# Second cross-attention with two banks each for turned probabilities and weighted values, and without warm-up products between its pairs

### What does this kernel compute?

```python
x = x + tanh(g_xattn[0]) * xattn_0(layernorm(x), ctx)        # 16 heads of 64
x = x + tanh(g_ffn[0])   * local_transformer(layernorm(x))   # 6 layers
x = x + tanh(g_xattn[1]) * xattn_1(layernorm(x), ctx, ctx)   # 16 heads of 8: the stage of this change
x = x + tanh(g_ffn[1])   * experts(layernorm(x))             # 8 experts, top 2

def xattn_1(q, k, v):            # 128 queries, 77 keys, D_MODEL 128, HEADS 16, D_K 8
    qh, kh, vh = heads(q @ Wq + bq), heads(k @ Wk + bk), heads(v @ Wv + bv)
    attn = softmax(qh @ kh.T / sqrt(D_K), axis=-1)
    return concat(attn @ vh) @ Wo + bo
```

### What does the change do?

In the last block (the second cross-attention) alone, odd groups use bank QK + 1 in place of PT for the turned probabilities and bank T in place of PV for the weighted values; even groups keep PT and PV. The two waits for the group before become waits for the group before that, and are left out for the first two groups. The product with zeros ahead of each product of scores is gone. `SECOND_PLAN` gets listed numbers, and so another order on each of the three engines.

```diff
 WARM = {"start": 9, "keys": 6, "drain": 2, "first_norm": 8, "residual": 2, "norm": 3, "gelu": 2, "second_norm": 11,
-        "second_queries": 1, "second": 1, "expert_norm": 7}
+        "second_queries": 1, "expert_norm": 7}
...
 SECOND_PLAN = {
-    "mask": evenly(-10, 1150), "scores": evenly(0, 1150), "transpose_probs": evenly(1400, 1150),
-    "weigh_values": evenly(2770, 1150), "transpose_heads": evenly(4600, 1150), "output": evenly(5250, 1150),
-
-    "exponent": evenly(803, 1150), "copy_probs": evenly(2319, 1150), "copy_heads": evenly(4900, 1150),
-
-    "minimum": evenly(450, 1150), "invert_sums": evenly(3390, 1150), "divide_heads": evenly(3594, 1150),
+    "mask": (-1, 213, 1526, 1996, 3141, 3612, 5152, 5366),
+    "scores": (0, 214, 1527, 1997, 3142, 3613, 5153, 5367),
+    "transpose_probs": (1741, 2211, 3356, 3827, 4939, 5624, 6737, 7420),
+    "weigh_values": (2692, 4083, 4511, 5881, 6309, 6970, 7668, 8329),
+    "exponent": (927, 1347, 2542, 2962, 4157, 4577, 6080, 6820),
+    "copy_probs": (2264, 3382, 3879, 4997, 5420, 6542, 7240, 7900),
+    "minimum": (577, 833, 2103, 2574, 3719, 4189, 5730, 6037),
+    "invert_sums": (3353, 4744, 5172, 6542, 6970, 7631, 8329, 8990),
+    "divide_heads": (3566, 4957, 5955, 6755, 7183, 7844, 9070, 9203),
+    "transpose_heads": evenly(20000, 10), "output": evenly(21000, 10), "copy_heads": evenly(20500, 10),
 }
...
+        def probs_bank(blk, g):
+
+            return (PT, QK + 1)[g % 2] if blk == LAST else PT
+
+        def heads_bank(blk, g):
+
+            return (PV, T)[g % 2] if blk == LAST else PV
...
                     pe.matmul(ps[:, S + g % 2, 0:GH * P], ident16[:], mask16[:], start=True, stop=False)
-                elif blk == LAST:
-                    keep_warm("second", S + g % 2)
...
             def transpose_probs(blk, g):
                 n, keys = G * blk + g, KEYS[blk]
-                if n >= 1:
+                if blk == LAST:
+                    if g >= 2:
+                        pe.wait_ge(pt_sb, n - 1)
+                elif n >= 1:
                     pe.wait_ge(pt_sb, n)
...
-                    tr = pe.transpose(ps[0:keys, PT, h * P:h * P + P], probs[:, n % 2, h, 0:keys], ident)
+                    tr = pe.transpose(ps[0:keys, probs_bank(blk, g), h * P:h * P + P], probs[:, n % 2, h, 0:keys], ident)
...
                 pe.wait_ge(pt_sb, n + 1)
-                if n >= 1:
+                if blk == LAST:
+                    if g >= 2:
+                        pe.wait_ge(o_sb, n - 1)
+                elif n >= 1:
                     pe.wait_ge(o_sb, n)
...
-                    mm = pe.matmul(ps[:, PV, h * width:(h + 1) * width], probs_t[0:keys, n % 2, h, :],
+                    mm = pe.matmul(ps[:, heads_bank(blk, g), h * width:(h + 1) * width], probs_t[0:keys, n % 2, h, :],
                                    source[0:keys, GH * g + h, :], start=True, stop=True)
```

More of the change, by code:

```diff
@@ L772, in copy_probs @@
                     act.wait_ge(pv_ps, n - 1)
-                act.activation(probs_t[0:keys, n % 2].rearrange("p h n -> p (h n)"), ps[0:keys, PT, 0:GH * P], ACT.Copy)\
+                act.activation(probs_t[0:keys, n % 2].rearrange("p h n -> p (h n)"), ps[0:keys, probs_bank(blk, g), 0:GH * P],
+                               ACT.Copy)\
                    .then_inc(pt_sb, 1)
@@ L1003, in minimum, with heads_of @@
                 dve.tensor_reduce(row_min[:, n % 2], found, AX.X, ALU.min).then_inc(mn_sb, 1)
-            def heads_of(blk):
+            def heads_of(blk, g):
                 hd = HC if blk == LAST else HD
-                return hd, ps[:, PV, 0:GH * (hd + 1)].rearrange("p (h d) -> p h d", h=GH)
+                return hd, ps[:, heads_bank(blk, g), 0:GH * (hd + 1)].rearrange("p (h d) -> p h d", h=GH)
             def invert_sums(blk, g):
                 n = G * blk + g
-                hd, heads = heads_of(blk)
+                hd, heads = heads_of(blk, g)
                 dve.wait_ge(pv_ps, n + 1)
```

### What did one profiled run look like?

One profiled execution on the slowest core, in us unless ns is written; L12 is line 12 of the kernel. 1 busy time (PEld: TensorE's weight loads), 2 busy tenths in 40 slices (PEclk: granted clock), 3 DMA queues, 4 the chain that ended last, 5 costly groups with the idle time before them and its releaser, 6 DMA issues.

```text
span 262.7 us, 5187 instructions; the slowest of 8 cores (256.6 to 262.7 us)
## 1 busy us (share of the span) xinstructions
PE 239.5 (91%) x1448; PEld 177.7 (68%) x1457; DVE 155.3 (59%) x527; ACT 161.9 (62%) x543; POOL 89.9 (34%) x111
## 2 busy tenths in 40 slices
PE   8699988998997989997999989998999968988996
PEld 3459844895566755795658855795658834857995
DVE  2013539954799448973599447973499443445333
ACT  2136626985598665995589765995589752652120
POOL 3062008900498005930198005930198000000000
PEclk9756999999999999999999999999999999999999
DMA  6999999993006000060004100060000000000000
GB/s 149 220 283 349 348 321 332 339 338 148 9 1 240 2 0 2 0 242 0 2 2 170 72 0 1 1 242 0 0 5 1 2 0 0 1 4 0 2 0 10
DMA packets 5566, 25.23 MB, mean 96 GB/s; under 512 B 780, under 2 KB 2124, under 8 KB 4770
## 3 DMA queue, kind: packets, MB, share of 16 engines
q1 hardware_dynamic: 5170, 24.31, 27.8%
q10 hardware_dynamic: 368, 0.59, 0.8%
HBM read 24.83 MB, written 0.07 MB: 95 GB/s over the span
## 4 chain that ended last, share of the span: by engine, by line
PE 39%; issue 33%; DVE 15%; POOL 4%; ACT 4%; DMA 3%; DVEq 0%; SPq 0%; POOLq 0%; ACTq 0%
PE ps L650 5%; PE ps L460 5%; PE ps L516 4%; DVE rot_cos L955 3%; DMA wkv_a<-in_wkv_a 3%; PE ps L546 3%; PE ps L660 3%; PE ps L622 3%; DVE rot_sin L968 2%; DVE turned L992 2%; PE ps L482 2%; POOL rstd L850 2%; PE ps L471 2%; PE ps L632 1%; PE ps L528 1%
## 5 line engine op out<-in xcount | busy, mean ns | idle before, releaser
L865 POOL TENSOR_TENSOR rnorm<-sumsq,minus_half 128x4 f32<-128x4 f32 x48 | 49.0, 1022 | 34.6 <-DVE sumsq L975 34.4
L765 ACT ACTIVATE probs<-ps,row_min 128x128 f32<-128x128 f32 (+1 forms) x128 | 38.3, 355 | 3.9 <-DVE row_min L1003 3.8
L850 POOL TENSOR_TENSOR rstd<-safe_var,minus_half 128x1 f32<-128x1 f32 x10 | 5.6, 556 | 94.5 <-DVE safe_var L1047 56.1
L460 PE MATMUL ps<-wqkv,x_shift_t 128*128 128x256 f32 x96 | 30.7, 412 | 3.3 <-DVE rot_cos L955 2.1
L1003 DVE TENSOR_REDUCE row_min<-ps 128x2 f32<-128x256 f32 (+1 forms) x64 | 25.1, 393 | 12.0 <-PE ps L516 9.1
L429 PE MATMUL ps<-warm 128*128 128x512 bf16 x95 | 29.2, 415 | 1.6 <-DVE warm L1130 1.2
L516 PE MATMUL ps<-keys_t,queries_t 128*128 128x256 f32 x96 | 29.3, 387 | 0.0
L858 POOL TENSOR_TENSOR rot_cos<-rot_cos,rot_sin 128x256 f32<-128x256 f32 x36 | 26.9, 749 | 6.2 <-DVE rot_sin L968 5.3
L773 ACT ACTIVATE probs_t<-ps 128x256 f32<-128x256 f32 (+1 forms) x64 | 24.5, 383 | 7.1 <-PE ps L528 6.5
L546 PE MATMUL ps<-values,probs_t 128*128 128x65 f32 x192 | 28.6, 272 | 0.0
L723 ACT ACTIVATE squares<-ps 128x256 f32<-128x256 f32 x48 | 18.6, 387 | 15.5 <-PE ps L460 15.1
(11 more groups left out here) (144 smaller groups left out, 451.4 us busy)
## 6 DMA issues: line engine op xcount, KB each, us to landing
wqkv<-in_wqkv SPq DMA_DIRECT2D x6, 1536.0 KB, 25.4
wqkv<-in_experts SPq DMA_DIRECT2D x8, 768.0 KB, 5.7
wo_w<-in_wo_w SPq DMA_DIRECT2D x6, 853.0 KB, 20.3
w_full<-in_w_full SPq DMA_DIRECT2D x6, 128.0 KB, 25.6
row<-in_row SPq DMA_DIRECT2D x1, 578.0 KB, 10.5
wqo_a<-in_wqo_a SPq DMA_DIRECT2D x1, 512.0 KB, 8.1
const<-in_const SPq DMA_DIRECT2D x1, 268.0 KB, 11.3
w_rest<-in_w_rest SPq DMA_DIRECT2D x1, 258.0 KB
```

Source lines behind the costliest of these rows:

```text
L460: pe.matmul(ps[:, QK + g % 2, 0:2 * GD], x_shift_t[:], wqkv[:, l % SLOTS, 2 * GD * g:2 * GD * (g + 1)], start=True, stop=True).then_inc(qk ...
L765: act.activation(probs[:, n % 2, h, 0:keys], found, ACT.Exp, bias=row_min[:, n % 2, h:h + 1], scale=-1.0).then_inc(p_sb, 1)
L865: pool.tensor_tensor(rnorm[:, m % 2], sumsq[:, m % 2], minus_half[:], ALU.pow).then_inc(rn_sb, 1)
```

### How fast was the old version?

| | before |
|---|---|
| device time, median of 3 runs | 265.37 us (264.04 to 265.98) |
| the profiled execution's own time | 264.51 us |
| its span, slowest of 8 cores (256.6 to 262.7) | 262.7 us |
| PE busy | 239.5 us (91%) |
| DVE, ACT busy | 155.3 us (59%), 161.9 us (62%) |
| granted TensorE clock, mean by core | 0.973 to 0.993 |
| granted TensorE clock, every stretch read from 200 us on | 1.00 (2.4 GHz) |
| second cross-attention, core 6 | 221.75 us (first scores) to 234.06 us (last division) |

### What was expected?

It took PE's 1.28 us round to bound the second cross-attention, with ACT about as tight afterwards. 1.0 + 6.4 + 1.1 + 1.2 made 9.7 us instead of 12.3, hence 265.4 - 2.6 = 262.8 us, within 261.7 to 264.8.

### What happened to the run time?

Faster: a run takes 1.1% less time than it did.

| | before | after |
|---|---|---|
| median, 13 runs each | 266.8 us (263.56 to 276.75) | 262.51 us (261.56 to 275.79) |
| ratio to before | | 0.9894, 95% interval 0.9856 to 0.9932 |
| the profiled execution's own time | 264.51 us | 265.19 us |
| its span, slowest core | 262.7 us | 263.4 us |
| second cross-attention, first scores to last division, all 8 cores | 12.31 to 12.32 us | 9.63 to 9.65 us |

The ratio and its interval leave out disturbed runs, such as the one of 275.79 us, in which the cores of one die ran slower. A gain of 1.06% of 266.8 us is 2.8 us, and the interval reaches from 1.8 to 3.8 us. The two medians of the table, which hold all runs, lie 4.3 us apart and overstate the gain.

A forecast was written before the change was run, and what follows sets the result against it.

The forecast's parts named there:

- The sum: Second cross-attention after the change: four pieces laid out in the new orders, 9.7 us, so 2.6 us less than 12.3.
- 6.4 us of ACT: Second cross-attention: eight pairs at 0.8 us each, 0.43 for the two exponents and 0.37 for the copy.
- 1.1 us of holes on ACT: Second cross-attention: ACT idle about 1.1 us, mostly at the first copy and at groups 6 and 7, whose scores come late.
- a round of PE: Second cross-attention before: period 1.28 us, made of 0.42 to transposes, 0.65 to products with values, 0.21 for zeros.
- a short wait of the transposes for the copy: Second cross-attention before: part of the 0.42 us between scores and transposes is waiting for the single bank; the change removes it.
- that subtraction: Second cross-attention: without the 0.21 us and the bank wait, PE could fall from 1.28 to an estimated 0.9 us a pair.
- nothing behind changes: Behind the second cross-attention: nothing changes, so all 2.6 us should reach the end, 265.4 to 262.8 us.
- counter-case: Second cross-attention: PE's clock falls in idle stretches, about 267.5 us; held unlikely, slower by over 1% given 0.05.

### Why was the prediction right?

**The main cause of the gain.** The second cross-attention became 2.67 us shorter at an unchanged clock (from 12.32 to 9.64 us, on each of eight cores within 0.01 us), and everything behind it took what it took before wherever the clock stayed at 1.00 there (28.64 and 28.65 us). Three parts share the gain. Two banks each alone brought the stage to 11.25 us (-1.07); with the new orders as well, 10.57 (-0.68 more); without the products with zeros, 9.64 (-0.93 more). How it splits depends on the order of the steps: with two banks and the old orders, leaving out the products with zeros took off only 0.41 us at full clock (11.25 to 10.84), and the new orders then 1.20. The new orders and the missing products with zeros help each other.

Both second banks were added together. With the new orders and without products with zeros, one bank for the turned probabilities instead of two cost about 2 us of stage, so this bank is needed; what the second bank for the weighted values gives by itself was not tried.

**The size.** The prediction was 2.6 us less, a ratio of 262.8 / 265.4 = 0.990; the stage gave 2.67 us, and the ratio of 0.9894 stands for 2.8. That the measured 262.51 us also lies near the predicted 262.8 is in part luck: the kernel before had a median of 265.37 us in the 3 runs that the forecast started from, and 266.8 in all 13. The prediction gave a gain below 1% the slightly higher chance (0.51 against 0.44); measured was 1.06%, with an interval from 0.68% to 1.44% that leaves this open.

**The sum.** It said 1.0 us to the first exponent, 6.4 us of ACT, 1.1 us of holes on ACT and 1.2 us from the last copy to the last division, 9.7 in all. In the timeline after, the first exponent starts 0.94 us behind the first scores, ACT is then under way for 7.50 us (226.04 to 233.54), of which it is busy for 6.37, and the last division ends 1.21 us later: 9.65 us. Following the orders through three queues with measured start-to-start times was exact to 0.1 us at this change. The same kind of count was 0.1 to 0.2 us off for the three other kernels with two banks each, and more than half a microsecond too low with one bank for the turned probabilities.

**What set the period before.** The prediction named two parts, 0.21 us for the product with zeros and a short wait of the transposes for the copy, and wrote as if a round of PE were a sum of them. Taking the products with zeros out of the kernel before shortened the period only from 1.28 to 1.20 us, not by 0.21. The trace of the kernel before shows why PE doesn't get all of it back. Core 6, the rows that continue the period shown ahead of the prediction:

```profile
226.69 0.32 DVE L1003 TENSOR_REDUCE row_min<-ps 128x2 f32<-128x154 f32 x1
...
227.90 0.21 PEld L528 LDWEIGHTS ps<-const,probs 128*77 128x77 f32 x2 [0.20 <-ACT probs_t L773]
...
228.76 0.42 PE L516 MATMUL ps<-head_keys_c,q_c 128*128 128x154 f32 x2
```

The scores that start at 226.23 release the minimum (226.69), the minimum releases the exponents (227.05), and the copy stands behind them on ACT (227.48); the transposes wait for its end (227.85) and start at 227.90, and two products with the values and one product with zeros later come the scores of 228.76. This chain spans two periods and holds only one of their two products with zeros; the other runs while PE waits. By that account the period falls by half of 0.21, about 0.1 us a pair. Measured were 0.08 with one bank and 0.41 / 7 = 0.06 with two banks and the old orders, so even half is on the high side. The record of busy time hides this loop: PE reads busy for 4.00 of 4.00 us in the middle of the stage before. The total was right because it was built from the queues and not from that subtraction.

**That nothing behind changes.** Right on cores whose clock stayed at 1.00. Some cores ran the experts at a clock of 0.81, two of eight in one profile of after, none in the other and none in the profile of before; such a core needs about 3 us more. One core of eight in the profile of before fell to 1.2 GHz for about 4 us right behind the stage and lost 0.6 us; none did in the two profiles of after. How often either happens to either kernel isn't settled, so the 0.1 to 0.2 us between 2.67 and 2.8, which lie within the interval in any case, may be their doing.

**The clock.** The prediction held a fall to 1.2 GHz unlikely because PE stayed busy for three quarters of the stage and some 11 products with zeros stood right ahead. The outcome was right, but that reason doesn't hold, and that the clock stayed was in this sense luck. With the products with zeros removed from the kernel before and nothing else done, the same products stood ahead of the stage and PE was busy for 8.49 of its first 10 us on a core still at full clock; yet the clock fell in the stage on all eight cores, with up to 15.45 us of stage, and the kernel was 0.54% slower (interval 0.11% to 0.98%). (Six of its cores also read 0.81 in the experts, so the fall in the stage need not be the whole of this loss.) With two banks and the old orders it fell on five of eight cores. With the new orders and one bank for the turned probabilities it fell on all eight, and the kernel had a median of 267.39 us beside 266.83 for the kernel before, about the 267.5 that the prediction gave its counter-case. The kernel after kept its clock on eight of eight cores in two profiles.

Why it did is not shown. PE's share of busy time in the stage doesn't tell the kernels apart: 8.87 of 9.65 us in the kernel after and 11.15 of 12.31 in the kernel before, which kept the clock, against 10.03 of 10.84 with two banks and the old orders, which lost it on most cores. Among the four kernels without products with zeros in the stage, the kernel after is the one whose PE has no gap from 4 us on (5.65 of 5.65 us, against 6.59 of 6.84 with the old orders and 5.63 of 6.35 with one bank for the turned probabilities); but core 0 kept its clock through the gaps of the old orders. Whether the missing gap kept the clock was not tried by itself. The Trainium skill, page "TensorE: Matmul & The Clock Gate", section "Part 1: The HAM clock gate", gives the gate on TensorE's clock two levels, 1.2 GHz when idle and 2.4 GHz under sustained work. The levels agree with the stretches at 0.50 and 1.00 here; idleness ahead of a fall doesn't, since core 5 with two banks and the old orders fell after 4 us in which PE was recorded busy for 3.44.

### What carries over to other kernels?

Where engines hand short pieces round, look for the loop of waits, not for the full engine: here a second buffer took 1.07 us off the stage, and a new order 0.68 or 1.20 us more, depending on what else stood in the queue. Work that seems only to keep the clock up can't be judged by its own time: its removal was worth 0.93 us in the dense order and made the kernel with one bank and the old orders slower, so try it together with the denser order and read the clock on all cores. Judge such changes by the length of their stage on all cores, since the cores' starts into it varied by 6 us.

### What was not expected of the hardware?

- The same instructions at the same distances can keep the clock on one core and lose it on another: with two banks and the old orders, all eight cores had 3.43 or 3.44 us of PE work in the first 4 us of the stage, and in each of the three stretches of 4 us ahead of it their PE work agreed within 0.06 us. Core 0 went on at 2.4 GHz and took 10.84 us; core 5 fell 4 us into the stage and took 14.17; three others fell about 9 us into it.
- A clock of 0.81, neither of the two levels, stood in the records of some cores from some 9 to 11 us behind the stage up to the end and cost each about 3 us (31.65 against 28.67 us for the same 208 or so products). The Trainium skill, page "TensorE: Matmul & The Clock Gate", section "Seeing it yourself", describes a peak-current limiter that takes a whole die to 13 sixteenths of the clock once three of its cores run dense products. The number agrees; the extent doesn't always, since with the products with zeros kept in the new orders cores 4 and 5 of one die read 0.81 and cores 6 and 7 of it 1.00 in one execution.
